# Softmax attention core: the reciprocal of the sums and its product with the values moved from VectorE to GpSimd

## The edit

GpSimd gets a loop over the 64 tiles, in which it waits for the tile's four sums, raises them to the power -1 (against a tile of constants that it fills first) and multiplies the values by the result. VectorE's loop keeps the reductions alone and no longer waits for the first fill of `vz`. ScalarE waits, before the first unit of a tile, for the reciprocals of the tile two before it, whose sums its new sums overwrite. TensorE's code stays as it is.

```diff
--- before.py
+++ after.py
@@ -2754,6 +2754,7 @@
     E = sb("E", [P, 3, HQ, T])
     vz = sb("vz", [P, 3, HQ, 32])
     mx, zs, rz = sb("mx", [P, 8]), sb("zs", [P, 8]), sb("rz", [P, 8])
+    minus = sb("minus", [P, HQ])
     s = {n: c.sem("qc_" + n) for n in ("vz0", "filled", "mx", "drained", "rz", "vz", "pv", "post")}
     ps = c.ps
     NTL, NU = B * TPB, B * TPB * HQ
@@ -2779,6 +2780,19 @@
         @block.gpsimd
         def _(e):
             e.memset(vz[:, :, :, :], 0.0).then_inc(s["vz0"], 1)
+            e.memset(minus[:, :], -1.0).then_inc(s["vz0"], 1)
+            e.wait_ge(s["vz0"], 2)
+            for n in range(NTT):
+                r = slice(HQ * (n % 2), HQ * (n % 2) + HQ)
+                hq = n // NTL
+                e.wait_ge(s["drained"], HQ * n + HQ)
+                e.tensor_tensor(rz[:, r], zs[:, r], minus[:, :], ALU.pow).then_inc(s["rz"], 1)
+                e.wait_ge(s["rz"], n + 1)
+                if n >= 3:
+                    e.wait_ge(s["pv"], n - 2)
+                e.tensor_tensor(vz[:, n % 3, :, 0:DH],
+                                v[:, n % NTL, hq * HQ * DH:(hq + 1) * HQ * DH].rearrange("p (h d) -> p h d", d=DH),
+                                rz[:, r].unsqueeze(2).broadcast_to([P, HQ, DH]), ALU.mult).then_inc(s["vz"], 1)
 
         @block.scalar
         def _(e):
@@ -2790,6 +2804,8 @@
             for u in range(NUU):
                 t, h = u // HQ, u % HQ
                 e.wait_ge(s["mx"], u + 1)
+                if t >= 2 and h == 0:
+                    e.wait_ge(s["rz"], t - 1)
                 if t >= 3 and h == 0:
                     e.wait_ge(s["pv"], t - 2)
                 e.activation(E[:, t % 3, h, :], slot(u), ACT.Exp, bias=mx[:, u % 8:u % 8 + 1],
@@ -2800,27 +2816,9 @@
 
         @block.vector
         def _(e):
-            e.wait_ge(s["vz0"], 1)
-
-            def weight(t):
-
-                r = slice(HQ * (t % 2), HQ * (t % 2) + HQ)
-                hq = t // NTL
-                e.wait_ge(s["drained"], HQ * t + HQ)
-                e.reciprocal(rz[:, r], zs[:, r]).then_inc(s["rz"], 1)
-                e.wait_ge(s["rz"], t + 1)
-                if t >= 3:
-                    e.wait_ge(s["pv"], t - 2)
-                e.tensor_tensor(vz[:, t % 3, :, 0:DH],
-                                v[:, t % NTL, hq * HQ * DH:(hq + 1) * HQ * DH].rearrange("p (h d) -> p h d", d=DH),
-                                rz[:, r].unsqueeze(2).broadcast_to([P, HQ, DH]), ALU.mult).then_inc(s["vz"], 1)
-
             for u in range(NUU):
                 e.wait_ge(s["filled"], u + 1)
                 e.tensor_reduce(mx[:, u % 8:u % 8 + 1], slot(u), AX, ALU.max, negate=True).then_inc(s["mx"], 1)
-                if u % HQ == 1 and u >= HQ:
-                    weight(u // HQ - 1)
-            weight(NTT - 1)
 
         @block.tensor
         def _(e):
```

## The computation

```python
scores = jnp.einsum('bthd,bshd->bhts', q, k) * softmax_scale
attention = jax.nn.softmax(scores, axis=-2)
post = jnp.einsum('bhts,bshd->bthd', attention, v)
```

## The kernel as it stood

| | us |
|---|---|
| median of three runs | 2427.45 (2424.94 to 2429.97) |
| profiled execution | 2432.53, span 2430.4 |
| stretch of the core, 1939 to 2276 us of the span | 337 |
| in it busy: PE / DVE / ACT / POOL | 280.15 / 311.44 / 305.64 / 0.42 |
| in 2100 to 2180 us busy: PE / DVE / ACT / POOL, of 80 | 67.49 / 75.86 / 73.96 / 0.00 |
| granted TensorE clock in 2100 to 2180 us | 0.98 |

### One profiled run, no edit

One profiled execution on the slowest core, in us unless ns is written; L12 is line 12 of the kernel. 1 busy time (PEld: TensorE's weight loads), 2 busy tenths in 40 slices (PEclk: granted clock), 3 DMA queues, 4 the chain that ended last, 5 costly groups with the idle time before them and its releaser, 6 DMA issues. The chain is left out here.

```text
span 2430.4 us, 41913 instructions
## 1 busy us (share of the span) xinstructions
PE 2080.9 (86%) x15601; PEld 1265.1 (52%) x15601; DVE 1711.7 (70%) x3952; ACT 1305.4 (54%) x2220; POOL 584.9 (24%) x458
## 2 busy tenths in 40 slices
PE   3999999998789999999987998989856588888756
PEld 2677777777544444454435766666634311111434
DVE  5677777776455646555447777777878799999677
ACT  2555555543245444445434665656624399999633
POOL 2333333332200100110005445454522100000221
PEclk9899999999889999999999999999977799999978
DMA  1000000000035533434440000000000230000000
GB/s 62 12 12 12 7 12 12 12 8 12 20 101 148 144 101 106 122 95 131 136 126 1 23 23 23 23 22 23 1 1 1 67 129 26 28 22 14 20 0 18
DMA packets 95740, 112.71 MB, mean 46 GB/s; under 512 B 30459, under 2 KB 69171, under 8 KB 95539
## 3 DMA queue, kind: packets, MB, share of 16 engines
q1 hardware_dynamic: 86323, 109.77, 15.9%
q10 hardware_dynamic: 9216, 0.27, 0.2%
HBM read 99.50 MB, written 10.49 MB: 45 GB/s over the span
## 5 line engine op out<-in xcount | busy, mean ns | idle before, releaser
L2820 DVE TENSOR_REDUCE qc_mx<-ps 128x1 f32<-128x1024 f32 x256 | 298.9, 1217 | 17.6 <-PE ps L2836 17.5
L2795 ACT ACTIVATE qc_E<-ps,qc_mx 128x1024 f32<-128x1024 f32 x256 | 285.0, 1115 | 28.0 <-DVE qc_mx L2820 27.9
L1247 DVE TENSOR_TENSOR mx_sg<-mx_sg,mx_us 128x512 f32<-128x512 f32 x192 | 134.4, 701 | 228.8 <-ACT mx_us L1633 228.6
L1629 ACT ACTIVATE mx_sg<-ps 128x512 f32<-128x512 f32 x192 | 114.7, 597 | 210.7 <-PE ps L1401 210.6
L2836 PE MATMUL ps<-qa_qs,qa_ks 64*128 64x512 bf16 x512 | 155.7, 392 | 54.1 <-ACT qc_E L2795 44.8
L1401 PE MATMUL ps<-mx_zT,mx_w 128*128 128x512 f32 x384 | 198.8, 599 | 2.2 <-DMA mx_w<-in_moe_w 2.2
L1414 PE MATMUL ps<-mx_sg,mx_w 128*128 128x512 f32 x384 | 195.3, 594 | 3.5 <-DMA mx_w<-in_moe_w 3.5
L1404 PE MATMUL ps<-mx_zT,mx_w 128*128 128x512 f32 x384 | 197.8, 597 | 0.0
L2836 PEld LDWEIGHTS ps<-qa_qs,qa_ks 64*128 64x128 bf16 x512 | 28.1, 95 | 227.0 <-ACT qc_E L2795 211.3
L2845 PE MATMUL ps<-qc_E,qc_vz 128*32 128x512 f32 x1024 | 140.7, 624 | 6.0 <-DVE qc_vz L2814 3.2
L1633 ACT ACTIVATE mx_us<-ps 128x512 f32<-128x512 f32 x192 | 114.7, 597 | 50.8 <-PE ps L1404 50.7
(11 more groups left out here) (424 smaller groups left out, 4642.4 us busy)
## 6 DMA issues: line engine op xcount, KB each, us to landing
mx_cb<-mx_rows SPq DMA_DIRECT2D x64, 384.0 KB, 3.6
mx_cb<-mx_rows SPq DMA_DIRECT2D x64, 256.0 KB, 4.0
mx_w<-in_moe_w SPq DMA_DIRECT2D x96, 128.0 KB, 2.1
mx_cb<-mx_rows SPq DMA_DIRECT2D x64, 128.0 KB, 3.6
mx_w<-in_moe_w SPq DMA_DIRECT2D x96, 64.0 KB, 3.6
gdn_Ab<-gdn_blocks SPq DMA_DIRECT2D x16, 256.0 KB, 3.2
la_W<-in_la_W SPq DMA_DIRECT2D x16, 256.0 KB, 3.0
qa_qs<-qk_rows SPq DMA_DIRECT2D x8, 512.0 KB, 3.9
```

The source lines that it names most:

```text
L1247: e.tensor_tensor(sg[:, r, :], sg[:, r, :], us[:, r, :], ALU.mult).then_inc(s["au"], 1)
L1629: e.activation(sg[:, r, :], ps[:, 2 * m % 4, :], ACT.Silu).then_inc(s["silu"], 1)
L2795: e.activation(E[:, t % 3, h, :], slot(u), ACT.Exp, bias=mx[:, u % 8:u % 8 + 1], accum_out=zs[:, u % 8:u % 8 + 1]).then_inc(s["drained"], 1)
L2820: e.tensor_reduce(mx[:, u % 8:u % 8 + 1], slot(u), AX, ALU.max, negate=True).then_inc(s["mx"], 1)
```

## Forecast, written ahead of the run

It took VectorE to set the core's pace, with TensorE's loop and ScalarE limiting the gain: 2427.5 - 13 for the tiles + 1 for the last tile = 2415 us, range 2406 to 2424, chance of faster 0.84.

## Measured

New time over old: 0.9965, so close to no change.

The changed kernel takes 2419.23 us (median of five runs, 2414.45 to 2421.04) against 2427.45 us before (five runs by now, 2423.37 to 2429.97). The ratio is 0.9965, with a 95% interval of 0.9949 to 0.9981: 8.2 us less, with 4.6 to 12.4 us inside the interval. The profiled execution took 2419.23 us, its span is 2417.4 us.

A forecast was written before the change was run, and what follows sets the result against it.

The forecast's parts named there:

- the 20 us: Core, VectorE: taking 0.31 us off it 64 times gains 20 us at most, if reductions ran unbroken, which they will not.
- this ring through TensorE: Core: TensorE's loop of fills and values, about 3.7 us, then reduction and exponentials; 0.31 us on it once in two tiles; 10 us.
- a second limit: Core, ScalarE: busy 73.96 of 80 us, needing about 4.55 us per tile plus the saves.
- the save, once in eight tiles: Core, ScalarE: a save of 1.01 us every eight tiles, which little slack will now hide.
- the prediction's opening, that VectorE sets the pace: Core: VectorE sets the pace with 256 reductions, idle for only 17.6 us.
- The size of the gain, 13 us: Core: 0.2 us for each of 64 tiles, taken between the bounds of 10 and 20 us.
- Its bound for VectorE: Core, VectorE: three reductions back to back took 3.48 us, so four take 4.64.
- GpSimd off the path: Core: weights ready some 1.5 us after the tile's fourth sum, TensorE wants them about 1.7 us after it.
- the slower outcome that the prediction feared: Core: GpSimd needing 3 us from sum to weights loses 0.6 us per tile, about 2453 us; chance of slower 0.07.
- The last tile, 1 us: End of the core: nothing covers GpSimd's work on the last tile's weights, so 1 us more.

## Looking back

### Why the prediction was right, and which terms were off

**The main cause.** The kernel is 8.2 us faster (2427.45 to 2419.23 us) because VectorE's reciprocal and product, 0.31 us per tile, left a ring of two tiles in which they lay once: reduction, exponentials, fill, values, fill, values, fill, reduction. The ring went from 9.93 to 9.61 us, the tile from 4.965 to 4.805, and 63 tiles times 0.16 are 10.1 us in the core, of which a longer last tile takes some back. This is shown by putting the same reciprocal and product back on VectorE, into tiles nobody reads, while GpSimd still made the weights: the tiles went back to 4.84 and 5.09 us and the kernel to 2430.5.

**That the 20 us would not all come: right.** The prediction named 20 us as the most and this ring through TensorE as what would hold it back, with ScalarE's work, 4.55 us per tile, as a second limit. With the second half of the values moved one unit later in TensorE's order, all work unchanged, the changed kernel's tile fell from 4.80 to 4.69 us and the kernel took 2407.5. So the 4.80 was set by the place of the two halves in TensorE's order, and not by ScalarE's work alone, which was the same. The prediction also feared that the save, once in eight tiles, would cost more with less slack. It did not: in both kernels eight tiles with a save take 0.5 us more than eight without (40.19 against 39.72 us before, 38.92 against 38.44 after). The kernel before took tiles of 4.84 and 5.09 us in turn, and under the same move all became 4.84 and it took 2414.4 us. So the prediction's opening, that VectorE sets the pace, was true of every second tile only: in the other, VectorE waited for TensorE.

**The size of the gain, 13 us: too large.** The prediction worked out 10 us from the ring and then took 0.2 us per tile, between that and the upper bound, though nothing in the rows let the tile beat the ring. The ring's own number, 0.16 us per tile, was the answer: 10.1 us. That is most of why the predicted 2415 us lay 4 us below the measured 2419.2. Its bound for VectorE was off as well: 3.48 us for three reductions contains the whole length of the last one, and the step between starts is 1.13, so VectorE's four reductions alone would need 4.53 us per tile and not 4.64. Neither VectorE's nor ScalarE's work by itself bound the tile of the changed kernel.

**GpSimd off the path: right.** Predicted were 1.5 us from the tile's fourth sum to the weights, and 1.7 until TensorE wants them. In the trace the power took 1.01 and the product 0.24 us, 1.33 from the start of one to the end of the other, and TensorE began the values 0.3 us after that. Without the power, which makes the weights 1.07 us sooner, the tile stayed at 4.80 us; with a second power it grew to 5.16 us and the kernel to 2442.6. The margin was thin but there: the slower outcome that the prediction feared, with GpSimd at 3 us from sum to weights, needed only some 0.3 us more on GpSimd to begin. The second power also bears out how that outcome was priced, with a delay of TensorE's halves counting by half in the tile: TensorE waited 0.64 us for the weights, and the tile grew by 0.36.

**The last tile, 1 us: right for GpSimd's longer way, too small for what came with it.** From the start of the last reciprocal or power to the next stage's first transfer the profiles show 4.22 us before and 6.91 after (the first row is of the kernel before, whose last reciprocal starts at 2270.35, the others of the kernel after):

```profile
2270.81 1.92 PE L2845 MATMUL ps<-qc_E,qc_vz 128*32 128x512 f32 x16 [1.68 <-DVE qc_vz L2814]
...
2254.28 1.01 POOL L2789 TENSOR_TENSOR qc_rz<-qc_zs,qc_minus 128x4 f32<-128x4 f32 x1 [3.50 <-ACT qc_E L2811]
2255.37 0.24 POOL L2793 TENSOR_TENSOR qc_vz<-qa_v,qc_rz 128x32 f32<-128x32 f32 x1
2255.66 3.41 PE L2843 MATMUL ps<-qc_E,qc_vz 128*32 128x512 f32 x16 [2.64 <-POOL qc_vz L2793]
```

0.9 us of the 2.7 is the power's longer way (1.38 us to the values instead of 0.46). Another 1.5 is the last values at a lower clock, 3.41 us instead of 1.92, after TensorE had idled 2.64 us, and 0.3 lies behind the save. In the kernel with reciprocal and product on both engines TensorE idled 2.65 us at the same place and the values took 1.92, so the part of the clock does not come every time.

**What the sum leaves.** In the two profiled executions the stretch from the first clearing of `vz` to the next stage's first transfer took 335.6 us before and 326.8 after, 8.8 less. The sum is 10.1 for the tiles, less 2.7 for the end, plus 1.6 for the drops of the clock told below: 9.0. The medians are 8.2 us apart. The 1.6 stood in no term of the prediction; that it takes back part of the two misses is luck. The profiled executions as a whole are 13.0 us apart, mostly since the one of before spent 4.6 us more ahead of this stage, where the two kernels run the same code.

**What stays open.** In both profiles the granted clock drops to half now and then in the core for some 3 us, with the values taking 1.84 us where they take 1.06 (a row of the kernel before):

```profile
2031.73 1.84 PE L2845 MATMUL ps<-qc_E,qc_vz 128*32 128x512 f32 x8 [0.40 <-ACT qa_post L2788]
```

Behind the stage's start, where the clock is low in every kernel, that is three times before and twice after, each time right behind a save. Before, the tile then took 7.15 us, where the same place without a drop took 5.57; after, 6.3, where the same place took 4.76. That makes 4.7 us against 3.1, a difference of 1.6. The profile with reciprocal and product on both engines has three such drops as well, those without the power and with two powers have two, and with the second half moved neither kernel has one until the last values. That fits the 12.2 us that the kernel before gained by that move, where 8 were worked out from the tiles. With TensorE's order as it was, the third drop goes with VectorE's work in these profiles, but there is one profile of each kernel, and whether the change makes the drops rarer is not shown.

### What to carry to other kernels

In a loop like this one, which turns a few PSUM buffers through three engines, relief of the busiest engine is worth what it takes off the longest ring of waits, divided by the tiles that the ring spans; write the ring down from the timeline, starting at the reduction that waits and going back to the same reduction a whole number of tiles earlier, and believe its sum over a middle between bounds. An engine with spare time can take over small work at several times its cost (1.25 us here for what took 0.31) as long as the consumer wants it later than that. And look at the order of the engine that feeds the ring: here, moving one pair of instructions took 12.2 us off the kernel before (2426.5 to 2414.4) and 11 to 12 off the changed one (measured on another chip), more than moving the arithmetic did. Shorter tiles make some 9 and 6 us of that; drops of the clock that no longer came, by one profile each, 4.7 and 3.1.

### What the runs showed of the hardware

Leaving out work of TensorE cost time here, by way of its clock. With 256 of the 512 queries of the second half left out, TensorE was busy 7.70 of 9.40 us in a stretch at the full clock and then fell to half, and this came back through most of the stage; a tile of 4.69 us became one of up to 7.1, and the kernel took 2466.9 us where the changed kernel with the whole work took 2419.2. In the changed kernel TensorE was busy 26.75 of 30 us in the stretch below, at the full clock, and the stage had only two short drops. That the work left out is the cause was tried in this one kernel only, and the amount of work is not all: with one pair of instructions moved and the same work, the two drops were gone.

```profile
2066.00:2096.00 30.00, 26.75 (x158) 4.79 (x154) 28.48 (x26) 28.75 (x51) 7.48 (x12) 1.00 0.03 8
```

The Trainium skill, "TensorE: Matmul & The Clock Gate", section "What's actually happening", describes a gate with two states, 1.2 and 2.4 GHz, set by how busy the engine has been lately. The traces agree on the two states, with 1.00 and 0.50 granted, and here the engine fell back while it was still busy most of the time.

GpSimd's product took 0.24 us, and 0.27 where VectorE's product with two inputs from SBUF ran beside it. These rows are of the kernel in which both engines make weights; in every second tile the two products do not meet, and there GpSimd's took 0.24 again:

```profile
2140.25 0.19 DVE L2825 TENSOR_TENSOR qc_vz<-qa_v,qc_rz 128x32 f32<-128x32 f32 x1
2140.27 0.27 POOL L2793 TENSOR_TENSOR qc_vz<-qa_v,qc_rz 128x32 f32<-128x32 f32 x1
```

The Trainium skill, "GPSIMD Engine Reference", section "Specifications", says that the two engines share their way to SBUF and contend when VectorE has two SBUF inputs; the trace agrees, with 0.03 us more for GpSimd's product, while VectorE's kept its 0.19. Beside the reductions, which read PSUM, GpSimd's power took 1.007 to 1.009 us each time and the reductions kept their mean of 1.217 us, as before: in the changed kernel the two did not disturb each other.
